# First attention: projections over 128 rows, fill-in work on other slots, and the greatest value found without GpSimd

### What is the reference?

```python
def _L0_attn_ref(x, Wq, bq, Wk, bk, Wv, bv, Wo, bo):      # x: layer norm of h, 4 x 333 x 192
    scale = max(max(abs(x)) / 127, 1e-8)                  # one value for the whole tensor
    xq = clip(round(x / scale), -128, 127) * scale
    Q, K, V = (xq @ W + b for the three), split into 12 heads of 16
    z = (Q @ K.T) * LOG2E
    z = z - max(z, axis=-1)
    p = exp2(floor(z)) * (1 + z - floor(z))
    attn = p / sum(p, axis=-1)
    return (attn @ V) joined over the heads @ Wo + bo
h = h + _L0_attn_ref(_layernorm(h), ...)
```

### Which lines change?

The norm reduces the absolute maximum of each of its four blocks as it goes. The four values are reduced on VectorE, and TensorE transposes them across partitions and back in place of GpSimd's all-reduce. Quantised rows are laid out as one block of 128 features and one of 64, the latter held twice; six instructions write them. Query and key projections use a matmul over 128 rows each and one pair over 64 rows each. The places of the fill-in work change, outputs are split over slots, the second pass follows 7 slots behind, the context has one bank and the other work three.

```diff
+                    if largest is not None:
+                        dve.wait_ge(normed, j + 1)
+                        nc.vector.tensor_reduce(largest[:, j:j + 1], out, AX.XY, ALU.max, apply_absolute_value=True)
...
-LAG = 9
+LAG = 7
...
-        wqk = sb("a0_wqk", [128, 2, C, HC * 128])
+        wqk = sb("a0_wqk", [128, 3, HC * 128])
         wv = sb("a0_wv", [128, C, D])
+        peak = sb("a0_peak", [Q, B])
+        line = sb("a0_line", [1, 128])
         wo = sb("a0_wo", [128, C, D])
         bqk = sb("a0_bqk", [128, 2, HC])
         bv = sb("a0_bv", [Q, C])
         bo = sb("a0_bo", [Q, C])
-        scale = sb("a0_scale", [Q, 2])
+        scale = sb("a0_scale", [128, 2])
         x8 = sb("a0_x8", [Q, C, N], I8)
...
-        FRONT, WEIGH, CTX, MISC = 0, 2, 4, 6
+        FRONT, WEIGH, CTX, MISC, MISCS = 0, 2, 4, 5, 3
...
         for n in range(CHUNKS):
-            for i in range(2):
-                for half in range(C):
-                    fill[max(6 * (n - 1) + 2 * i + half, -1)].append(("proj", n, i, half))
+            for part, at in enumerate((0, 2, 3)):
+                fill[max(6 * (n - 1) + at, -1)].append(("proj", n, part))
         for b in range(B):
             for t in range(ST):
-                fill[max(18 * b - 3 + 6 * t, -1)].append(("value", b, t))
+                fill[max(18 * b - 2 + 6 * t, -1)].append(("value", b, t))
         for n in range(CHUNKS):
-            fill[6 * n + 7].append(("max", n))
-            for t in range(ST):
-                fill[6 * n + 12 + 2 * t].append(("ctx", n, t))
+            fill[6 * n + 6].append(("max", n))
+            for t, at in enumerate((10, 11, 13)):
+                fill[6 * n + at].append(("ctx", n, t))
             fill[6 * n + 17].append(("turn", n))
         for b in range(B):
-            fill[18 * b + 33].append(("back", b))
-            fill[18 * b + 35].append(("out", b))
+            for c in range(C):
+                fill[18 * b + 34 + c].append(("back", b, c))
+                fill[18 * b + 40 + 6 * c].append(("out", b, c))
 
...
-                    pool.wait_ge(s_max, 1)
-                    pool.partition_all_reduce(scale[:, 0:1], scale[:, 1:2], Q, bass.bass_isa.ReduceOp.max)\
-                        .then_inc(s_all, 1)
 
...
                         if u[0] == "proj":
-                            _, n, i, half = u
+                            _, n, part = u
                             b, ch = divmod(n, HC)
-                            if half == 0:
-                                free_misc(u[:3])
+                            cols, m128 = slice(b * SEQ, (b + 1) * SEQ), slice(ch * 128, (ch + 1) * 128)
                             pe.wait_ge(s_xq, b + 1)
-                            last = nc.tensor.matmul(ps[:, bank(u[:3]), 0:SEQ], wqk[:, i, half, ch * 128:(ch + 1) * 128],
-                                                    xq[:, half, b * SEQ:(b + 1) * SEQ], start=half == 0, stop=half == 1)
-                            if half:
-                                last.then_inc(s_pj, 1)
+                            if part < 2:
+                                free_misc(u)
+                                nc.tensor.matmul(ps[:, bank(u), 0:SEQ], wqk[:, part, m128], xq[:, 0, cols],
+                                                 start=True, stop=False)
+                            else:
+                                for i in range(2):
+                                    r = slice(64 * i, 64 * i + 64)
+                                    nc.tensor.matmul(ps[:, bank(("proj", n, i)), 0:SEQ], wqk[r, 2, m128], xq[r, 1, cols],
+                                                     start=False, stop=True).then_inc(s_pj, 1)
                         elif u[0] == "value":
                             _, b, t = u
                             free_misc(u)
                             pe.wait_ge(s_xq, b + 1)
                             at = b * SEQ + t * RT
-                            for c in range(C):
-                                last = nc.tensor.matmul(ps[0:RT, bank(u), 0:D], xq[:, c, at:at + RT], wv[:, c, :],
-                                                        start=c == 0, stop=c == C - 1)
-                            last.then_inc(s_v, 1)
+                            nc.tensor.matmul(ps[0:RT, bank(u), 0:D], xq[:, 0, at:at + RT], wv[:, 0, :], start=True, stop=False)
+                            nc.tensor.matmul(ps[0:RT, bank(u), 0:D], xq[0:64, 1, at:at + RT], wv[0:64, 1, :],
+                                             start=False, stop=True).then_inc(s_v, 1)
...
-                            if t == 0 and n >= 2:
-                                pe.wait_ge(s_cx, n - 1)
+                            if t == 0 and n:
+                                pe.wait_ge(s_cx, n)
                             for j in range(HQ):
-                                last = nc.tensor.matmul(ps[HPAD * j:HPAD * (j + 1), CTX + n % 2, 0:SEQ],
+                                last = nc.tensor.matmul(ps[HPAD * j:HPAD * (j + 1), CTX, 0:SEQ],
                                                         ve[:, b % 2, t, HQ * ch + j, :], pf[:, n % 2, t, j, :],
                                                         start=t == 0, stop=t == ST - 1)
...
+                    pe.wait_ge(s_max, 1)
+                    nc.tensor.transpose(ps[0:1, MISC + 1, 0:Q], peak[:, 0:1], m.ident(Q)).then_inc(s_all, 1)
+                    pe.wait_ge(s_max, 2)
+                    nc.tensor.transpose(ps[:, MISC + 2, 0:1], line[:, :], m.ident(1)).then_inc(s_all, 1)
...
-                        nc.vector.tensor_scalar(xq[0:Q, :, cols], x8[:, :, cols], scale[:, 0:1], None, ALU.mult)\
-                            .then_inc(s_xq, 1)
-
-                    nc.vector.tensor_reduce(scale[:, 1:2], m.x[0:Q, :, :], AX.XY, ALU.max,
-                                            apply_absolute_value=True).then_inc(s_max, 1)
+
+                        for c, at, n, half, to in ((0, 0, Q, 0, 0), (1, 0, 32, 0, Q), (1, 32, 32, 1, 0), (1, 64, 32, 1, 32),
+                                                   (1, 32, 32, 1, 64), (1, 64, 32, 1, 96)):
+                            ins = nc.vector.tensor_scalar(xq[to:to + n, half, cols], x8[at:at + n, c, cols],
+                                                          scale[to:to + n, 0:1], None, ALU.mult)
+                        ins.then_inc(s_xq, 1)
+
+                    nc.vector.tensor_reduce(peak[:, 0:1], peak[:, :], AX.X, ALU.max).then_inc(s_max, 1)
                     dve.wait_ge(s_bo, 1)
                     nc.vector.tensor_tensor(bo[:, :], ps[0:Q, MISC, 0:C], m.vec[:, VC["a0_bo"], :], ALU.add)\
                         .then_inc(s_bias, 1)
+                    dve.wait_ge(s_all, 1)
+                    nc.vector.tensor_reduce(line[:, 0:1], ps[0:1, MISC + 1, 0:Q], AX.X, ALU.max).then_inc(s_bias, 1)
+                    dve.wait_ge(s_bias, 2)
+                    nc.vector.tensor_scalar(line[:, 1:128], bc(line[:, 0], 127, 1), 1.0, None, ALU.mult).then_inc(s_max, 1)
                     nc.vector.memset(cn[Q:128, :, :], 0.0).then_inc(s_zr, 1)
-                    dve.wait_ge(s_all, 1)
-                    nc.vector.tensor_scalar(scale[:, 0:1], scale[:, 0:1], 1.0 / 127.0, 1e-8, ALU.mult, ALU.max)\
+                    dve.wait_ge(s_all, 2)
+                    nc.vector.tensor_scalar(scale[:, 0:1], ps[:, MISC + 2, 0:1], 1.0 / 127.0, 1e-8, ALU.mult, ALU.max)\
                         .then_inc(s_sc, 1)
```

More of the change, by code:

```diff
@@ L148, in layer_norm @@
 def layer_norm(m, name, src, dst, nblk, blk, eps, gamma=None, beta=None, background=None,
-               loads=(), add_to=None):
+               loads=(), add_to=None, largest=None):
     nc, ps = m.nc, m.ps
@@ L913, in _ @@
                     nc.vector.memset(m.h_all[Q:128, :, :], 0.0)
-                    nc.vector.memset(m.cen_all[Q:128, :, :], 0.0)
                     nc.vector.memset(m.ones[:, :], 1.0)
@@ L1002, in attention0 @@
         pf = p[:, :, :, :, :].bitcast(F32)
-        FRONT, WEIGH, CTX, MISC = 0, 2, 4, 6
+        FRONT, WEIGH, CTX, MISC, MISCS = 0, 2, 4, 5, 3
         layer_norm(m, "a0_ln", m.h_all, m.x, *LN_ALL, 1e-5, loads=(
-            (wqk[:, :, :, :], m.d["a0_wqk"]), (wv[:, :, :], m.d["a0_wv"]), (wo[:, :, :], m.d["a0_wo"]),
-            (bqk[:, :, :], m.d["a0_bqk"]), (bv[:, :], m.d["a0_bv"])))
+            (wqk[:, :, :], m.d["a0_wqk"]), (wv[:, :, :], m.d["a0_wv"]), (wo[:, :, :], m.d["a0_wo"]),
+            (bqk[:, :, :], m.d["a0_bqk"]), (bv[:, :], m.d["a0_bv"])), largest=peak)
         fill = {s: [] for s in range(-1, SLOTS0 + 30)}
         for n in range(CHUNKS):
-            for i in range(2):
-                for half in range(C):
-                    fill[max(6 * (n - 1) + 2 * i + half, -1)].append(("proj", n, i, half))
+            for part, at in enumerate((0, 2, 3)):
+                fill[max(6 * (n - 1) + at, -1)].append(("proj", n, part))
         for b in range(B):
             for t in range(ST):
-                fill[max(18 * b - 3 + 6 * t, -1)].append(("value", b, t))
```

(89 more changed lines are left out.)

### What does the profiler show before the change?

The page is one execution under the profiler, slowest core; times in us unless marked ns, Lnnn a source line. Parts: engine busy times, 40 slices in busy tenths (PEclk is TensorE's granted clock), DMA queues, the critical chain, the costliest instruction groups (busy, mean ns, idle before and its releaser), DMA issues. The chain is left out here.

```text
span 997.0 us, 13408 instructions
## 1 busy us (share of the span) xinstructions
PE 815.3 (82%) x5050; PEld 591.8 (59%) x5050; DVE 427.5 (43%) x1039; ACT 308.8 (31%) x610; POOL 241.4 (24%) x222
## 2 busy tenths in 40 slices
PE   3768999987858999988898399999826987937996
PEld 2547777766533444433643288888715665736995
DVE  6843665212343545450499322233213334662332
ACT  1334444531112545442332011111013344412331
POOL 5377200010000000000022506546311012252442
PEclk9978999976866999995789599999958998958999
DMA  4994000000100000000125717754163200127672
GB/s 104 275 281 107 13 1 1 1 1 23 48 0 1 1 1 1 1 2 0 52 70 223 284 61 266 235 178 119 13 183 112 83 11 11 25 46 226 226 224 75
DMA packets 48115, 89.33 MB, mean 90 GB/s; under 512 B 8805, under 2 KB 36893, under 8 KB 46004
## 3 DMA queue, kind: packets, MB, share of 16 engines
q1 hardware_dynamic: 36212, 76.16, 23.5%
q0 software_dynamic: 10384, 11.30, 5.0%
q10 hardware_dynamic: 1456, 1.02, 0.4%
HBM read 65.36 MB, written 23.07 MB: 89 GB/s over the span
## 5 line engine op out<-in xcount | busy, mean ns | idle before, releaser
L1248 DVE TENSOR_REDUCE a_neg<-ps 111x2 f32<-111x666 f32 x72 | 61.4, 853 | 76.4 <-PE ps L1150 76.4
L1188 ACT ACTIVATE a_p<-ps 111x666 int32<-111x666 f32 x72 | 52.2, 726 | 81.2 <-PE ps L1162 81.2
L1150 PE MATMUL ps<-a_k,a_q 32*111 32x333 f32 x288 | 61.9, 507 | 11.3 <-DVE a_neg L1248 11.1
L1162 PE MATMUL ps<-a_q,a_k 32*111 32x333 f32 x288 | 63.1, 516 | 2.4 <-ACT a_p L1188 2.0
L1616 ACT ACTIVATE ex_silu<-ps 128x501 f32<-128x501 f32 x32 | 18.8, 589 | 149.0 <-PE ps L1571 149.0
L1563 PE MATMUL ps<-ex_xa,ex_w 128*128 128x167 f32 x384 | 59.6, 312 | 2.1 <-DVE ex_hidden L1635 1.5
L1563 PEld LDWEIGHTS ps<-ex_xa,ex_w 128*128 128x128 f32 x384 | 56.6, 194 | 4.5 <-DVE ex_xb L1628 2.4
L1417 POOL MEMSET y_rows<- 111x2304 f32 x1 | 2.0, 2017 | 207.0 <-POOLq L133 207.0
L1635 DVE TENSOR_TENSOR ex_hidden<-ex_silu,ps 128x501 f32<-128x501 f32 x32 | 21.6, 677 | 71.1 <-ACT ex_silu L1616 69.7
L1080 PE MATMUL ps<-cen,a_wqk 128*128 128x333 f32 x96 | 44.3, 553 | 7.9 <-DVE cen L1224 7.9
L2245 ACT ACTIVATE h<-ps,l_bw 128x128 f32<-128x128 f32 x108 | 29.8, 375 | 66.4 <-PE ps L2134 66.4
(11 more groups left out here) (331 smaller groups left out, 1742.0 us busy)
## 6 DMA issues: line engine op xcount, KB each, us to landing
ex_w<-in_e_gu SPq DMA_DIRECT2D x16, 1152.0 KB, 10.9
slot_x<-txt_zeros SPq DMA_DIRECT2D x5, 2470.0 KB, 26.6
l_bw<-in_e_w SPq DMA_DIRECT2D x18, 675.0 KB, 4.1
ex_w<-in_e_d SPq DMA_DIRECT2D x16, 576.0 KB, 8.4
l_we<-in_e_w SPq DMA_DIRECT2D x8, 576.0 KB, 7.7
l_bx<-slot_x SPq DMA_DIRECT2D x18, 130.0 KB
txt_w<-in_txt_w SPq DMA_DIRECT2D x4, 576.0 KB
y_rows<-y_rows SPq DMA_DIRECT2D x2, 999.0 KB
```

What stands on the lines that cost most here:

```text
L1150: last = nc.tensor.matmul(ps[0:RT, FRONT + i, 0:SEQ], q[r, n % 4, t * RT:(t + 1) * RT], k[r, n % 4, :], start=True, stop=True)
L1162: last = nc.tensor.matmul(ps[0:RT, WEIGH + i, 0:SEQ], k[r, n % 4, t * RT:(t + 1) * RT], q[r, n % 4, :], start=True, stop=True)
L1188: nc.scalar.activation(p[:, n % 2, t, 2 * pair:2 * pair + 2, :], ps[0:RT, WEIGH:WEIGH + 2, 0:SEQ], ACT.Relu, bias=127.0 * MANT, scale=LOG2 ...
L1248: nc.vector.tensor_reduce(neg[:, n % 2, t, 2 * pair:2 * pair + 2, DH], ps[0:RT, FRONT:FRONT + 2, 0:SEQ], AX.X, ALU.max, negate=True).then_ ...
```

### How fast was the old version?

| what | measured |
|---|---|
| median of 3 runs | 998.01 us |
| profiled execution, its own time | 998.76 us |
| span of its trace | 997.0 us |
| TensorE matmul busy | 815.3 us (82%) |
| VectorE busy | 427.5 us (43%) |
| ScalarE busy | 308.8 us (31%) |
| GpSimd busy | 241.4 us (24%) |
| mean granted TensorE clock | 0.883 of full speed |

### What was expected?

No engine alone bounds the attention: front slots chain scores and VectorE's reduction, or TensorE sets those with more fill-in. Start saves 5 us, loop loses 2, tail saves 4: 7 us of 998, so 991 us, range 979 to 1001.

### Did it help?

New time over old: 1.0099, so slower.

The change made the kernel slower: 1012.51 us as the median of 20 runs (1002.15 to 1022.45) against 998.55 us before, a ratio of 1.0099 with a 95% interval of 1.0074 to 1.0124, or about 10 us. The ratio leaves out five of the changed kernel's runs, those more than 1.5% above its fastest, and none of the kernel before; the medians of all runs lie 1.4% apart. The profiled execution took 1005.4 us (998.76 us before).

The account below looks back on a forecast made before the run.

Parts of the forecast that it names:

- the loop that was to lose 2 us: 72 front slots: fill-in savings against a query-correction wait of about 0.4 us per chunk and quantisation overruns; 2 us longer.
- The three later quantisations: In the loop, on VectorE: each overruns the 0.92 us gap by about 1.4 us, 4 us together, only partly repaid.
- the growth at 1.3 us: Quantisation, counted at the start: five more small instructions, about 0.3 us each by half of 0.56 us, add 1.3 us.
- The strongest way to a slower kernel: Lighter early slots leave TensorE idle, longer stretches at half clock, both new waits cost in full: about 1003 us.
- The 5 us that were to be saved at the start: Norm to first scores: reductions moved into the norm's gaps, transposes for GpSimd, fewer serial projections, less longer quantisation: 5 us.
- The steps on the loop's fill-in: 72 slots: projections free one matmul place per chunk; other work shares two of six slots; second pass waits about 0.4 us.
- The 4 us that were to be saved in the tail: After the loop: two slots of 0.92 plus 0.73 us fall away, 3.3 us, plus part of an output: 4 us saved.

### Why was the prediction wrong?

The forecast was 991 us with a range of 979 to 1001 us and most of the chance on no change or a gain; the measured ratio of 1.0099 (1.0074 to 1.0124) is a loss of about 10 us, and the median of 1012.51 us lies above the range. That the ratio falls just inside "within 1%", to which the forecast gave 0.56, is luck: the loop that was to lose 2 us lost 14.45 us in the trace (165.79 us instead of 151.34 us).

The main cause: the new layout of the quantised rows needs seven VectorE instructions per image where two did, 2.95 us instead of 1.12 us, and they stand as one block in the loop's chain of scores, reduction, next scores. At the second and the third of the three blocks in the loop TensorE runs out of work for 2.15 and 2.14 us and then gets about half of its clock (1.2 of 2.4 GHz; 0.54 and 0.52 of full speed in the stretches behind them) for some 7 us. With the same instructions given out over four slots and all else as changed, the kernel took 1.0014 of the time before instead of 1.0099: 8.5 of 10 us came back.

Point by point:

- "The three later quantisations overrun VectorE's 0.92 us gap by about 1.4 us each, 4 us together". The mechanism was seen, the size was not, and this is the step that failed. The stop alone is 2.0 us for each of two blocks; the first block lies in a stretch at half clock, and giving it out shortened nothing in the trace (first 14 slots 36.8 us against 36.0 us). The six instructions took 2.39 us where one took 0.56 us, 1.83 us more; the forecast put the growth at 1.3 us, five instructions of about 0.3 us by halving the one of twice the width (five halves of 0.56 us are 1.4 us). One over 96 x 333 takes 390 ns and one over 96 x 666 takes 563 ns. So 333 elements more cost 173 ns, and by estimate, if an element costs the same in both, about 217 ns (390 less 173) belong to the instruction whatever its width. The Trainium skill has a like rule in "VectorE: DVE Perf Modes", section "The TRN2 errata — SBUF-src ops pay a fixed extra latency per instruction": operations that read SBUF are slower than their specification "by a fixed cost per instruction, not by a constant factor"; the two sizes above agree that a large part of each instruction is fixed.
- The second failed step is a term that the sum of 2 us for the loop put at nothing: what the clock does after the stop. Filling TensorE's wait with three matmuls whose results nobody reads kept the clock at 1.00 behind both blocks and shortened the 18 slots behind them by 3.06 and 2.87 us in the traces, more than the stop itself costs (2.02 and 2.01 us); in run time the kernel took 1.0058 of the time before (1.0026 to 1.0090) instead of 1.0099. The Trainium skill describes this in "TensorE: Matmul & The Clock Gate", section "HAM oscillation — how this bites in real kernels": matmuls that wait for a DMA between their pieces lose the clock each time and start the next piece slowly. The waits in that page's case are longer than the 2.15 and 2.14 us here; the two stretches at 0.54 and 0.52 show that these were enough.
- The strongest way to a slower kernel was given as early slots that leave TensorE idle, longer stretches at half clock and both new waits in full, 1003 us. Half clock was the right word, but what cost most was not the early slots, it was the stop and the slow stretch at the blocks in the middle of the loop, 9.96 us for two. The first 14 slots did take 36.0 us instead of 33.6 us.
- The 5 us that were to be saved at the start were wrong: from the norm's first centring to the first reduction 29.46 us are left of 29.82 us. From the new block's beginning to the projections it is 6.41 us instead of 9.34 us, 2.93 us less. But the reductions inside the norm made that 1.50 us longer (15.73 against 14.23 us), the last of them in full, 0.84 us; and projections, values and first scores ran at half clock until the first reduction, 7.32 us against 6.25 us (0.50 of full speed granted, against 0.64).
- The steps on the loop's fill-in were right in kind and small. Six slots at full clock take 11.98 us after (348.32 to 360.30 us) and 11.94 us before (336.76 to 348.70 us): the freed projection matmul is paid for by the slot of the query correction, in which scores and second pass run one after the other instead of interleaved (2.20 us), and by a slot with both values and context (2.47 us). That is a gain that went nowhere, not the loss.
- The 4 us that were to be saved in the tail held and were low: 24.63 us instead of 30.96 us, 6.3 us saved. Part of it goes with a higher granted clock, 0.86 in that stretch against 0.67 before.

With the quantisation given out, the rest of the change is worth nothing although the tail is shorter. In that trace the attention takes 211.98 us against 212.12 us before: the tail gives 5.15 us and the start 0.24 us, and the loop takes them back with 156.59 us, 5.25 us above the kernel before. Of these, 3.2 us lie in the first 14 slots, at half clock until 311 us, and 2.06 us in the others, among which the slots with a split output take 3.76 us, two per image, where slots of that place without one take 2.47 us (before, one slot of 3.6 us per image).

What stays open: whether the change causes the low clock of the first 14 slots or one execution merely shows it. That was not tried: with TensorE's wait filled the same slots took 34.6 us and began at full clock.

### What carries over to other kernels?

In a loop whose engines hand each slot to one another, the room for side work is the idle time of that one slot; work that fits in pieces costs nothing there, and as a block it stops the chain. Before splitting an instruction for the sake of a layout, take its fixed part from two sizes in the trace, and count what TensorE will lack while the block runs. If a TensorE wait grows in the forecast, look in the traces for what followed waits like it, and add the slow stretch behind it as a term of its own.

### What did the hardware show that was not expected?

- A TensorE stop of 2.15 us in a loop that was otherwise busy to the full (9.99 of 10.00 us ahead of it) was followed by some 7 us at half clock; a stop of 1.00 us in the middle of the loop, in the kernel before with six instructions, and one of 0.28 us, with the wait filled, were not. Stops of that length are not safe everywhere: in the early slots of the kernel before TensorE waited 0.96 and then 0.95 us, at full clock, and its next scores ran at half clock, 1.45 us instead of 0.81 us:

```profile
301.35 0.81 PE L1150 MATMUL ps<-a_k,a_q 32*111 32x333 f32 x4 [0.95 <-DVE a_neg L1248]
...
303.12 1.45 PE L1150 MATMUL ps<-a_k,a_q 32*111 32x333 f32 x4 [0.20 <-DVE a_neg L1248]
```

- Three matmuls per block whose results nobody reads made the kernel faster, 1.0058 (1.0026 to 1.0090) instead of 1.0099 (1.0074 to 1.0124) of the kernel before.
- A VectorE instruction over 32 rows takes as long as one over 96. By form, in the loop of the kernel after, and last the double-width one in the loop of the kernel before (the mean in ns is the number before the second bar):

```profile
L1230 DVE TENSOR_SCALAR cen<-a_x,a_scale 32x333 f32<-32x333 int8 x15 | 5.8, 385 | 0.2
...
L1230 DVE TENSOR_SCALAR cen<-a_x,a_scale 96x333 f32<-96x333 int8 x3 | 1.2, 390 | 0.1
...
L1224 DVE TENSOR_SCALAR cen<-a_x,a_scale 96x666 f32<-96x666 int8 x3 | 1.7, 563 | 0.1
```
